# A transformer block on one core: the turn's order changed on all engines, the key projection in another PSUM ring

## Chip, core and metric

One Trainium2 chip, one of its cores. Times are device microseconds of one execution. The engines are called here TensorE (PE in the views; PEld is its weight load), VectorE (DVE), ScalarE (ACT), GpSimd (POOL) and the sync engine (SP), which only issues transfers. Each engine runs its own instruction list in order; engines wait for each other on semaphores.

## The reference, cut to what matters

Sixteen batches of 256 tokens, width 256, all float32. Three residual sub-blocks follow each other, each on a layer norm of its input:

```python
q, k = xpos(hn @ wq, hn @ wk); v = hn @ wv                     # retention, 8 heads
R = (q @ k.T) * scale * decay_mask                             # causal
y = (silu(hn @ wg) * group_norm(R @ v)) @ wp
x = x + y
kk, vv = split((ctx @ W_src + b) * mask)                       # cross attention, ctx width 512
att = softmax(mask((xn2 @ W_tgt + b) @ kk.T))                  # 8 heads, 256 keys
x = x + concat(xn2, att @ vv) @ W_out + b
w, experts = softmax(top2(silu(xn3 @ rw1 + b) @ rw2 + b))      # router, 8 experts, hidden 512
x = x + xn3 + sum(w * expert(xn3))
```

## The kernel before

The kernel has two phases. Phase one runs the retention, the cross attention and the router on one batch after the other and scatters each token's row to the slots of its two experts in HBM. Phase two (from 906 us of the profile) runs 72 tiles of 128 rows through the experts; the change doesn't touch it.

Phase one is a software pipeline of turns. Turn `i` works on three batches at once: the retention of batch `i` (names with `r_`), the cross attention of batch `j = i - 1` (`x_`) and the router of batch `k = i - 2` (`z_`). A prologue does the retention of batch 0; turns 1 to 15 are full (turn 1 without a router part), turn 16 (`turn(B)`) has no retention part and also splits expert weights, and a last one has only the router. There is a function `turn` for each engine, with that engine's steps in an order written out by hand; a step has the same name on several engines (`r_g` on TensorE makes the gate product, on ScalarE its tanh; `r_gate` on VectorE finishes it).

Most products are float32 split in two parts ("high", made by ScalarE, and "low", the rest, made by VectorE or GpSimd as a difference), so `product` issues three matmuls for each chunk. These are the dense products: `r_qk`, `r_v`, `r_g` (projections of the retention), `x_q`, `x_k`, `x_v` (projections of the cross attention; `x_k` has 24 matmuls, `x_v` 12 for each half of the tokens), `x_out`. The light ones are score products with 32 rows of contraction (`r_scores` in groups of three, three and two heads, `x_scores`), transposes (`x_probs` turns the probabilities of two heads), products with 8 columns (`r_var`, `z_lg`, `z_rank`) and with narrow outputs (`r_out`, `x_u`).

PSUM has eight banks: a ring of three for the `r` items of a batch, one of four for the `x` items, one bank for the `z` items. `R_ITEMS`, `X_ITEMS` and `Z_ITEMS` name in order the engine that reads each item last, and an item waits for the last reader of the item that held its bank before (`r_free`, `x_free`, `z_free`). Each ring's items must be made in the order of their numbers. So the order of steps on TensorE and these lists go together.

Chains between engines that matter below:

- `x_x2` (VectorE: residual and statistics), `root(j, 2)` (GpSimd: a power of -0.5), `x_norm3` (VectorE), and behind it in VectorE's list `r_low`, which `r_qk` of the next turn needs.
- `r_scores` (TensorE), `r_decay` (VectorE: times the decay mask), `r_out` (TensorE), `r_sq` (ScalarE: squares), `r_var` (TensorE, then VectorE), `groups` (GpSimd: a power and two parts), `r_gt` (TensorE), `r_rb`, `r_y` (VectorE), `x_y` (TensorE).
- `x_scores`, `x_max` (VectorE), `x_exp` (ScalarE), `x_probs` (TensorE; copied out by VectorE for odd heads and ScalarE for even ones), `x_u`.
- `z_lg` (TensorE), `z_route`, `z_pick` (VectorE), `z_rank` (TensorE), `z_slots` (VectorE), `scatter` (GpSimd: four indirect transfers).
- `context` (SP: the next batch's context), `high_context` (ScalarE), `low_context` (GpSimd), `x_k` (TensorE).

## Time and profile before

| | us |
|---|---|
| runs (three) | 1205.23, 1206.46, 1206.49; median 1206.46 |
| profiled execution, its own time | 1204.2 |
| its span, first to last instruction | 1202.4 |
| phase one, with prologue and tables | 0 to 906 |
| phase two | 906 to 1202 |
| TensorE busy in the span | 1043.9 (87%) |
| VectorE, ScalarE, GpSimd busy | 757.5, 530.4, 417.4 |

The time of an execution is 1.8 us above its span. A busy TensorE is one with a matmul under way, not one at its peak. The granted clock is a share of 2.4 GHz: 1.00 is 2.4 GHz and 0.50 is 1.2 GHz, and a value between them is a mean over a stretch with both. A row of a timeline merges equal neighbours ("x16") and gives start and length; what stands in brackets is idle time of the engine just before it and who ended it.

### The profile page before, as it was taken

How to read it: one execution, taken by the hardware profiler on the slowest of the kernel's cores; microseconds unless marked ns; L12 is line 12 of the kernel's file. 1: busy time of each engine (PE TensorE's matmuls, PEld its weight loads, DVE VectorE, ACT ScalarE, POOL GpSimd, SP SyncE). 2: the span in 40 equal slices, each digit the busy share in tenths (PEclk: the TensorE clock that was granted, in tenths of full speed). 3: DMA queues.
4: the chain of work that ended last, by engine and by line, in shares of the span. 5: the costliest groups of instructions: out<-in, count | busy, mean ns of one | idle time of the engine just before them, and what ended most of it. 6: DMA issues, size and time to landing. Idle time of an engine off the chain costs nothing.

```text
span 1202.4 us, 28841 instructions
## 1 busy us (share of the span) xinstructions
PE 1043.9 (87%) x8640; PEld 917.6 (76%) x8641; DVE 757.5 (63%) x2131; ACT 530.4 (44%) x1368; POOL 417.4 (35%) x370
## 2 busy tenths in 40 slices
PE   4689899998989899898998989988528999999994
PEld 3578788887878777787887878877417999999993
DVE  6466767667676776766767666675783444444441
ACT  2243635445354443635436354453714444444442
POOL 1213243242432424234142432424141444433343
PEclk8699998999999999999989999999858999999997
DMA  5110101101011010110101011004422444444442
GB/s 181 63 32 7 35 29 47 39 18 39 26 48 39 18 39 26 39 41 26 39 18 39 26 48 39 18 32 189 146 64 52 72 68 69 70 66 70 70 70 27
DMA packets 45998, 62.71 MB, mean 52 GB/s; under 512 B 7792, under 2 KB 38528, under 8 KB 45840
## 3 DMA queue, kind: packets, MB, share of 16 engines
q1 hardware_dynamic: 31376, 43.78, 11.6%
q0 software_dynamic: 14016, 18.01, 9.3%
q10 hardware_dynamic: 576, 0.53, 0.1%
q8 instruction: 17, 0.28, 0.1%
q14 instruction: 13, 0.11, 0.0%
HBM read 38.78 MB, written 23.48 MB: 52 GB/s over the span
## 4 chain that ended last, share of the span: by engine, by line
PE 47%; DVE 25%; issue 11%; POOL 6%; ACT 6%; DMA 3%; DVEq 1%; POOLq 0%; SPq 0%; ACTq 0%
PE psum L538 39%; DVE R L1023 3%; ACT pr L1517 3%; DVE nmx L1084 3%; POOL rstd L1707 3%; PE psum L901 2%; PE psum L555 2%; DVE stats L966 2%; POOL rot_a L1712 2%; DVE xn L975 2%; DVE pT L1096 2%; DMA out<-yo,yi 2%; PE psum L882 1%; POOL veps L1705 1%; PE psum L720 1%
## 5 line engine op out<-in xcount | busy, mean ns | idle before, releaser
L1799 POOL DMA_INDIRECT out<-yo,yi x72 | 111.6, 1549 | 187.0 <-DMA out<-yo,yi 152.7
L1517 ACT ACTIVATE pr<-psum,nmx 128x256 f32<-128x256 f32 x256 | 118.7, 487 | 64.8 <-DVE nmx L1084 64.8
L1728 POOL TENSOR_TENSOR ctx_l<-ctx_raw,ctx_h 128x1024 fp32r<-128x1024 f32 x16 | 38.0, 2377 | 256.1 <-ACT ctx_h L1503 256.1
L538 PE MATMUL psum<-w,xT 128*128 x432 | 120.3, 415 | 0.4 <-DVE xT L1393 0.4
L538 PE MATMUL psum<-w,hT 128*128 x864 | 120.0, 288 | 0.2 <-issue 0.2
L538 PEld LDWEIGHTS psum<-w,hT 128*128 128x128 f32 x864 | 106.9, 189 | 0.7 <-issue 0.7
L1084 DVE TENSOR_REDUCE nmx<-psum 128x2 f32<-128x512 f32 x128 | 79.4, 684 | 38.6 <-PE psum L538 38.6
L1398 DVE TENSOR_TENSOR hT<-psum,hT 128x512 fp32r<-128x512 f32 x72 | 49.8, 691 | 77.1 <-ACT hT L1663 77.1
L538 PEld LDWEIGHTS psum<-w,xT 128*128 128x128 f32 x432 | 77.2, 192 | 14.3 <-issue 0.8
L720 PE MATMUL psum<-ident,pr 128*128 128x128 f32 x512 | 84.8, 335 | 3.1 <-ACT pr L1517 3.1
L1663 ACT ACTIVATE hT<-psum 128x512 fp32r<-128x512 f32 x72 | 43.1, 599 | 93.9 <-PE psum L901 93.9
L1751 POOL DMA_INDIRECT slot_in<-xn,posu x64 | 64.9, 1014 | 51.9 <-DVE posu L1200 34.8
L720 PEld LDWEIGHTS psum<-ident,pr 128*128 128x128 f32 x512 | 73.4, 172 | 8.1 <-ACT pr L1517 4.5
L1705 POOL TENSOR_SCALAR veps<-mv 128x2 f32<-128x2 f32 x48 | 15.6, 326 | 180.8 <-DVE mv L970 175.4
L538 PE MATMUL psum<-qT,kT 32*128 32x256 f32 (+1 forms) x768 | 50.0, 311 | 28.4 <-DVE gate L1016 25.6
L1393 DVE TENSOR_TENSOR xT<-psum,xT 128x256 fp32r<-128x256 f32 x72 | 30.6, 425 | 67.2 <-ACT xT L1653 67.1
L538 PE MATMUL psum<-R,vc 128*64 128x256 f32 (+1 forms) x512 | 54.7, 360 | 18.3 <-DVE R L1023 18.3
L538 PEld LDWEIGHTS psum<-qT,kT 32*128 32x128 f32 x768 | 43.6, 216 | 30.9 <-DVE gate L1016 27.2
L1023 DVE TENSOR_TENSOR R<-psum,DM 128x384 f32<-128x384 f32 x128 | 63.7, 549 | 4.7 <-PE psum L538 4.4
L1712 POOL TENSOR_TENSOR rot_a<-rot_a,sq 128x512 f32<-128x512 f32 x32 | 47.3, 1477 | 55.2 <-DVE sq L1004 55.2
L538 PEld LDWEIGHTS psum<-R,vc 128*64 128x64 f32 x512 | 40.5, 148 | 29.9 <-DVE R L1023 21.4
L538 PE MATMUL psum<-w_p,gate 128*128 128x256 f32 x256 | 58.1, 380 | 0.3 <-DVE xc L1131 0.3
(211 smaller groups left out, 2632.4 us busy)
## 6 DMA issues: line engine op xcount, KB each, us to landing
xt<-slot_in SPq DMA_DIRECT2D x72, 130.0 KB, 2.1
ctx_raw<-in_ctxT SPq DMA_DIRECT2D x16, 512.0 KB, 3.4
w<-in_ew SPq DMA_DIRECT2D x16, 512.0 KB, 7.1
xa<-in_x SPq DMA_DIRECT2D x16, 256.0 KB, 3.7
out<-xc SPq DMA_DIRECT2D x16, 256.0 KB, 2.2
mrow<-in_maskrow SPq DMA_DIRECT2D x16, 128.0 KB, 3.6
out<-yo,yi POOLq DMA_INDIRECT x72, 3.8
pr<-in_wsT SPq DMA_DIRECT2D x1, 1024.0 KB, 9.8
```

The source lines that it names most:

```text
L538: return nc.tensor.matmul(o, l, r, start=first, stop=last)
L720: last = nc.tensor.transpose(xbank(n)[:, (s * KD + g) * P:(s * KD + g + 1) * P], pr[:, g * HPG + r, s * P:(s + 1) * P], ident[:])
L1023: V.tensor_tensor(R[:, h, :], rbank(R_S[h])[:, 0:SC], DM[:, h, :], ALU.mult).then_inc(r_by_dve, 1)
L1084: V.tensor_reduce(nmx[:, t, r::HPG], xbank(n).rearrange("p (g s) -> p g s", g=KD), AX.X, ALU.max, negate=True).then_inc(nmx_s, 1)
L1398: V.tensor_tensor(hT[:, slot, 1, :], psum[:, 4 + slot, :], hT[:, slot, 0, :].bitcast(f32), ALU.subtract).then_inc(hT_lo, 1)
L1517: ins = A.activation(pr[:, h, :], xbank(n)[:, g * T:(g + 1) * T], ACT.Exp, bias=nmx[:, t, h:h + 1], accum_out=rsum[:, t, h:h + 1])
L1663: A.activation(hT[:, slot, 0, :], psum[:, 4 + slot, :], ACT.Copy).then_inc(hT_hi, 1)
L1707: G.tensor_tensor(rstd[:, n, :], veps[:, n, :], mhalf[:, 0:TPB], ALU.pow).then_inc(rstd_s[n], 1)
L1712: G.tensor_tensor(rot_a[:, t, :], rot_a[:, t, :], rot_b[:, t, :], ALU.add).then_inc(rot, 1)
L1728: G.tensor_tensor(ctx_l[:].rearrange("p c s -> p (c s)"), ctx_raw[:].rearrange("p c s -> p (c s)"), ctx_h[:].rearrange("p c s -> p (c s)") ...
L1751: G.indirect_dma_start(slot_in[:, :], bass.IndirectOffsetOnAxis(ap=posu[:, t, k:k + 1], axis=0), xn3[:, t, :], None).then_inc(scattered, 16)
L1799: G.indirect_dma_start(out[:, :], bass.IndirectOffsetOnAxis(ap=yi[:, k:k + 1], axis=0), yo[:, k, :], None, compute_op=ALU.add).then_inc(ad ...
```

## The change

- The order of steps in a turn is rewritten on TensorE, VectorE and ScalarE, and in part on GpSimd. On TensorE the four `x_probs` in a row become pairs between the score groups; `x_k` (24 matmuls) comes between `x_scores(j, 1)` and `r_out`; `r_out` is cut in two halves, and `z_lg` and the second gate product `r_g(i, 1)` stand between them; `z_r1` comes later; `x_v(i, 0)` of the next turn's cross attention moves from the start of the next turn to the end of this one, and `r_gt` and `r_rb` each move one place ahead.
- `x_k` uses a bank of the `r` ring (item 16, `R_NK`), and the numbers of all later items shift; the `x` ring loses that item and has a free place.
- VectorE: score decays come ahead of routing; `x_k` comes earlier; `z_slots`, `z_pick` and `r_norm1b` come later. ScalarE: `high_context` moves between two `x_probs`, `z_r1` and `r_g(i, 1)` come later. GpSimd: `groups` comes ahead of the four transfers of `scatter`, and `bias_x1` ahead of `low_context`.
- `x_out(j, 0)` waits for the low part of `uT` only at its third chunk.
- In turn 16 the splitting of expert weights 1 to 3 on ScalarE stands together behind `x_v(j, 1)`. The prologue is reordered in the same manner; there the split of `w_s` is made on VectorE before the first decays.

No product, copy or transfer is added or taken out.

```diff
-R_ITEMS = (["dve"] * 4 + ["dve"] * 2 + ["act"] * 2 + ["dve"] + ["dve"] * 8 + ["dve"] * 3 + ["act"]
-           + [None] + ["dve"] * 2)
-(R_XT, R_QK, R_G, R_QT, R_KT, R_V, R_S, R_O, R_VAR, R_GT, R_RB) = (
-    0, 1, (3, 8), 4, 5, (6, 7), (9, 10, 11, 12, 13, 14, 15, 16), 17, 19, 20, 22)
+R_ITEMS = (["dve"] * 4 + ["act"] + ["dve"] * 2 + ["act"] + ["dve"] * 8 + ["dve"] * 5 + ["act"] + ["dve"] * 2)
+(R_XT, R_QK, R_G, R_V, R_QT, R_KT, R_S, R_NK, R_O, R_VAR, R_GT, R_RB) = (
+    0, 1, (3, 18), (4, 7), 5, 6, (8, 9, 10, 11, 12, 13, 14, 15), 16, (17, 19), 20, 21, 22)
```

The turn on TensorE:

```diff
                 if r: r_xt(i)
-                if x: x_v(j, 0)
                 if x: x_y(j)
                 if z: z_t3(k)
                 if r: r_qk(i)
-                if z: z_r1(k, 0)
-                if x: x_t2(j)
-                if z: z_r1(k, 1)
                 if r: r_g(i, 0, 0)
                 if r: r_g(i, 0, 1)
-                if x: x_q(j)
-                if r: r_qkt(i)
-                if x: x_v(j, 1)
+                if x: x_t2(j)
                 if r: r_v(i, 0, 0)
                 if r: r_v(i, 0, 1)
+                if x: x_q(j)
+                if x: x_v(j, 1)
+                if r: r_qkt(i)
                 if x: x_scores(j, 0)
                 if r: r_v(i, 1, 0)
                 if r: r_v(i, 1, 1)
+                if z: z_r1(k, 0)
+                if z: z_r1(k, 1)
+                if r: r_scores(i, R_TRIOS[0])
+                if x: x_probs(j, 0, 0)
+                if x: x_probs(j, 0, 1)
+                if r: r_scores(i, R_TRIOS[1])
+                if x: x_probs(j, 0, 2)
+                if x: x_probs(j, 0, 3)
+                if r: r_scores(i, R_TRIOS[2])
+                if x: x_scores(j, 1)
+                if r: x_k(i)
+                if r: r_out(i, 0)
+                if z: z_lg(k)
                 if r: r_g(i, 1, 0)
                 if r: r_g(i, 1, 1)
-                if z: z_lg(k)
-                if r: r_scores(i, R_TRIOS[0])
-                for h in range(4):
-                    if x: x_probs(j, 0, h)
+                if x: x_probs(j, 1, 0)
+                if x: x_probs(j, 1, 1)
+                if r: r_out(i, 1)
+                if x: x_probs(j, 1, 2)
+                if x: x_probs(j, 1, 3)
                 if z: z_rank(k)
-                if r: r_scores(i, R_TRIOS[1])
-                if x: x_scores(j, 1)
-                if r: r_scores(i, R_TRIOS[2])
-                if r: r_out(i)
-                for h in range(4):
-                    if x: x_probs(j, 1, h)
                 if r: r_var(i)
                 if x: x_u(j)
                 if x: x_rb(j)
-                if r: x_k(i)
+                if r: x_v(i, 0)
                 elif x: pe.drain().then_inc(x_filled, 1)
+                if r: r_gt(i)
                 if x: x_out(j, 0)
-                if r: r_gt(i)
+                if r: r_rb(i)
                 if x: x_out(j, 1)
-                if r: r_rb(i)
```

The turn on VectorE:

```diff
                 if x: x_max(j, 0, range(4))
                 if x: x_values(j)
+                if r: r_decay(i, R_TRIOS[0])
+                if x: x_probs(j, 0, 1)
+                if r: r_decay(i, R_TRIOS[1])
+                if x: x_probs(j, 0, 3)
+                if r: r_decay(i, R_TRIOS[2])
+                if x: x_max(j, 1, range(4))
+                if z: z_r1(k)
+                if r: x_k(i)
+                if more: r_norm1a(i + 1)
+                if z: z_route(k)
+                if r: r_z(i, 0)
                 if r: r_gate(i, 1)
-                if z: z_route(k)
-                if r: r_decay(i, R_TRIOS[0])
                 if z: z_pick(k)
-                if x: x_probs(j, 0, 1)
-                if x: x_probs(j, 0, 3)
-                if r: r_decay(i, R_TRIOS[1])
-                if x: x_max(j, 1, range(4))
-                if r: r_decay(i, R_TRIOS[2])
-                if z: z_slots(k)
-                if more: r_norm1a(i + 1)
-                if more: r_norm1b(i + 1)
                 if x: x_rinv(j)
                 if x: x_probs(j, 1, 1)
+                if r: r_z(i, 1)
                 if x: x_probs(j, 1, 3)
+                if z: z_slots(k)
                 if last: low_weights(1, 3)
-                if r: r_z(i)
                 if r: r_var(i)
+                if more: r_norm1b(i + 1)
                 if x: x_u(j)
-                if r: x_k(i)
-                elif x: dve.drain().then_inc(x_by_dve, 1)
```

The turn on ScalarE:

```diff
                 if x: x_exp(j, 0, 0)
                 if x: x_exp(j, 0, 1)
                 if r: r_v(i, 1)
                 if x: x_exp(j, 0, 2)
-                if r: r_g(i, 1)
                 if x: x_exp(j, 0, 3)
-                if z: z_route(k)
                 if x: x_probs(j, 0, 0)
+                if r: high_context(i)
                 if x: x_probs(j, 0, 2)
-                if r: high_context(i)
+                if z: z_r1(k)
                 for h in range(4):
                     if x: x_exp(j, 1, h)
-                if r: r_sq(i)
+                if r: r_sq(i, 0)
+                if z: z_route(k)
+                if r: r_g(i, 1)
                 if x: x_probs(j, 1, 0)
+                if r: r_sq(i, 1)
                 if x: x_probs(j, 1, 2)
...
                 if x: x_u(j)
+                if r: x_v(i, 0)
+                elif x: act.drain().then_inc(x_by_act, 1)
                 if r: high_k(i)
                 if r: r_gt(i)
```

The turn on GpSimd:

```diff
                 if r: rotate(i)
+                if x: bias_x1(i - 1)
                 if r: low_context(i)
-                if x: bias_x1(i - 1)
                 if not isinstance(i, int) or i < B - 1: root(i + 1, 0)
+                if r: groups(i)
                 if z: scatter(i - 2)
-                if r: groups(i)
                 if r: low_keys(i)
                 if x: root(i - 1, 2)
```

## Rows read from the trace of the kernel before

**Rows 1.** Page, busy time, share of the span and instructions of each engine.
```profile
PE 1043.9 (87%) x8640; PEld 917.6 (76%) x8641; DVE 757.5 (63%) x2131; ACT 530.4 (44%) x1368; POOL 417.4 (35%) x370
```

**Rows 2.** Windows by turn and phase: length, busy time by engine, clock, DMA.
```profile
core 0: us, PE busy (x) PEld busy (x) DVE busy (x) ACT busy (x) POOL busy (x), PEclk, DMA share, GB/s
357.00:408.00 51.00, 46.23 (x423) 40.62 (x423) 35.86 (x98) 23.30 (x66) 18.43 (x18) 0.97 0.10 34
...
561.00:613.00 52.00, 48.55 (x422) 42.68 (x423) 36.04 (x98) 23.29 (x66) 18.41 (x19) 0.90 0.10 33
...
818.00:860.00 42.00, 32.57 (x259) 26.97 (x256) 25.41 (x71) 21.02 (x60) 10.56 (x12) 0.85 0.59 220
```

**Rows 3.** Windows, one full turn in three stretches, columns as above.
```profile
366.27:391.98 25.71, 23.03 (x169) 20.09 (x169) 18.31 (x40) 12.11 (x33) 5.21 (x6) 1.00 0.14 46
391.98:408.23 16.25, 14.07 (x168) 12.61 (x168) 13.92 (x51) 9.12 (x31) 6.59 (x6) 0.89 0.02 8
408.23:417.37 9.14, 9.14 (x89) 7.93 (x89) 3.74 (x9) 2.12 (x4) 6.64 (x6) 1.00 0.12 44
```

**Rows 4.** Timeline of TensorE: key projection, first router logits, head groups, two sets of transposes.
```profile
359.46 0.39 PE L538 MATMUL psum<-ctx_h,w_s 128*128 128x256 f32 x1
...
362.32 0.28 PE L538 MATMUL psum<-ctx_h,w_s 128*128 128x256 f32 x1
...
389.49 0.95 PE L538 MATMUL psum<-w_r,r 128*128 128x8 f32 x8
391.98 0.91 PE L538 MATMUL psum<-qT,kT 32*128 32x256 f32 x18 [1.54 <-DVE gate L1016]
392.82 3.21 PE L720 MATMUL psum<-ident,pr 128*128 128x128 f32 x16
...
403.76 1.97 PE L720 MATMUL psum<-ident,pr 128*128 128x128 f32 x16
```

**Rows 5.** Windows of 1 us in the same turn, columns as above.
```profile
394.10:395.10 1.00, 1.00 (x7) 1.00 (x6) 0.98 (x5) 0.07 (x1) 0.00 (x0) 0.50 0.00 0
...
404.10:405.10 1.00, 1.00 (x11) 1.00 (x10) 0.13 (x2) 1.00 (x3) 0.59 (x2) 1.00 0.00 0
```

**Rows 6.** Groups of VectorE in one turn: count, busy, mean ns, idle before.
```profile
L1016 DVE SCALAR_TENSOR_TENSOR gate<-gate,psum 128x512 f32<-128x512 f32 x2 | 1.4, 682 | 1.3 <-ACT gate L1466 1.3
L1029 DVE TENSOR_TENSOR gate<-psum,gate 128x512 f32<-128x512 f32 x2 | 1.3, 680 | 0.0
...
L1063 DVE SCALAR_TENSOR_TENSOR rot_a<-psum,b_k,mrow 128x256 f32<-128x256 f32 x2 | 0.9, 476 | 0.0
...
L1147 DVE SCALAR_TENSOR_TENSOR r<-r1th,r 128x512 f32<-128x512 f32 x1 | 0.7, 680 | 0.0
...
L1061 DVE TENSOR_SCALAR neg<-mrow 128x256 bf16<-128x256 f32 x1 | 0.3, 294 | 0.8 <-PE psum L538 0.8
```

**Rows 7.** Timeline of VectorE: first instruction of the slots, and what follows them.
```profile
402.05 0.16 DVE L1189 TENSOR_TENSOR row<-psum,run 128x16 f32<-128x16 f32 x1
...
403.09 0.75 DVE L966 BATCH_NORM_STATS2 stats<-xa 128x6 f32<-128x256 f32 x2
```

**Rows 8.** Timeline of VectorE at a turn's start: norm, then low part.
```profile
370.69 0.74 DVE L975 TENSOR_SCALAR xn<-xc,mv,rstd 128x256 f32<-128x256 f32 x2 [1.35 <-POOL rstd L1707]
371.34 0.69 DVE L989 TENSOR_TENSOR xnT<-psum,xnT 128x512 fp32r<-128x512 f32 x1
```

**Rows 9.** Timeline of GpSimd: first of four scatter transfers, then the groups.
```profile
405.62 1.08 POOL L1751 DMA_INDIRECT slot_in<-xn,posu  x1 [0.18 <-issue]
...
410.52 2.94 POOL L1716 TENSOR_TENSOR grt<-gvt,mhalf 128x16 f32<-128x16 f32 x1
```

**Rows 10.** Lines L1751 and L1716: duration ns min/median/max, first and last start.
```profile
L1751 POOL DMA_INDIRECT slot_in<-xn,posu x64: 957/962/1777, 149.4 to 896.8; - x64
...
L1716 POOL TENSOR_TENSOR grt<-gvt,mhalf x16: 2900/2936/4883, 48.9 to 818.1; 128x16 f32<-128x16 f32 x16
```

**Rows 11.** Timeline of TensorE in the prologue.
```profile
54.51 0.60 PE L642 MATMUL psum<-ident,gr_parts 128*16 128x128 f32 x2 [5.90 <-POOL gr_parts L1722]
```

More of the change, by code:

```diff
@@ L847, in _ @@
             r_g(0, 0, 1)
+            pe.wait_ge(const_lo, C_V)
+            r_v(0, 0, 0)
+            r_v(0, 0, 1)
             r_qkt(0)
[L849 to L852 removed]
+            r_v(0, 1, 0)
+            r_v(0, 1, 1)
+            for trio in R_TRIOS:
+                r_scores(0, trio)
+            pe.wait_ge(const_lo, C_S)
+            x_k(0)
+            r_out(0, 0)
             r_g(0, 1, 0)
             r_g(0, 1, 1)
[L855 to L857 removed]
+            r_out(0, 1)
             pe.wait_ge(ld["const"], CONSTS * 16)
             r_var(0)
+            x_v(0, 0)
+            pe.drain().then_inc(x_filled, 1)
             r_gt(0)
[L861 to L863 removed]
             pe.wait_ge(sel_s, 2)
@@ L1292, in _ @@
             low_const(C_V, w_vc[:], vc_raw)
+            r_gate(0, 0)
+            r_low_qk(0)
             dve.wait_ge(ld["decay"], 2 * 16)
```

145 lines of the change are left out of this document (67 added, 78 removed).

## Prediction

> **What bounds the kernel now.** I read the page first, then windows by phase, then the waits inside one turn. TensorE is busy 1043.9 of 1202.4 us [rows 1], so only its waits and its clock can be won back. Phase two is untouched, which leaves phase one. There the windows by turn show one pattern: a full turn takes 51.1 us (366.27 to 417.37, the three stretches of [rows 3] added up) and has TensorE busy 46.2 and VectorE busy 36.0.
>
> I cut a turn where its steps hand over. The first stretch, from `r_xt` to the first score group, takes 25.71 us with 2.68 of TensorE idle. The second, to the products of `x_u`, takes 16.25 with 2.18 idle and the only clock below 1.00, a mean of 0.89. The third takes 9.14 and has no idle time [rows 3]. In the middle one VectorE is busy 13.92 of 16.25 us: here VectorE sets the pace, and TensorE waits for banks that VectorE empties. The largest single wait is 1.54 us before the first score group, for the bank that the second gate product holds until VectorE's `r_gate` [rows 4]. Right behind it the clock is at 0.50, its 1.2 GHz level; ten microseconds later, among transposes of the same kind, it is at 1.00 [rows 5]. The same sixteen transposes take 3.21 us at the low level and 1.97 at the high one [rows 4]: a loss of 1.24 us on TensorE.
>
> How much of the loss is on the path? Two of the fifteen turns have a much longer low stretch: the mean clock of one is 0.90, not 0.97, yet it takes 52 us, not 51 [rows 2]. So most of it hides behind VectorE, and I credit the clock itself with nothing of its own.
>
> **The change part by part.** No work is added or removed, so a turn changes by what is moved across the two cuts and by which waits come or go. One turn, all at the high clock:
>
> First stretch. `x_v(j, 0)`, the second gate product and `z_lg` leave it. `x_k` is 24 matmuls in 3.0 us (359.46 to the end of the last step at 362.44, one matmul each 0.12) [rows 4]; `x_v` for half the tokens and a gate product have 12 each, so 1.5 us each; `z_lg` takes 0.95 [rows 4]. That is 3.95 us. The old idle 2.68 [rows 3] goes too: the wait for `r_gate(1)` because the first group no longer needs that bank, the one for rotated keys because `x_v(j, 1)` now runs meanwhile. New waits: with 1.5 us of `x_v` gone from the start, TensorE has only `r_xt` and `x_y` to do (some 3.9 us) while statistics, `root(j, 2)`, `x_norm3` and `r_low` run. VectorE's norm starts 4.42 us after `r_xt` and `r_low` ends at 5.76 [rows 8]; `r_rb` now comes ahead of `x_out(j, 1)`, which lets `r_y` (two of the size of `r_z`'s 0.68 [rows 6]) run under it, and brings `r_low` to about 5.0. TensorE loses 0.6 there. Before the first group it waits about 0.3 for ScalarE's copy of `r_v(i, 1)`, which stands behind two `x_exp`; I add 0.2 for small ones. 25.7 - 3.95 - 2.7 + 1.1 = 20.2 us.
>
> Second stretch. VectorE decides it. Its busy time there was 13.92 [rows 3]. Out go `z_slots` (1.0, 402.05 to 403.09 [rows 7]), `r_norm1b` (0.7, as the norm in [rows 8]) and the 0.2 us of `r_z` that lay before the cut. In come both `r_z` (1.3), `r_gate(1)` (0.7), `z_r1` (0.7) and `x_k` (0.3 and 0.9) [rows 6]. That makes 15.9. The old stretch had 2.33 us of VectorE not busy; the 1.3 of it spent waiting for GpSimd (as long as before the norm in [rows 8]) goes with `r_norm1b`, which leaves 1.0 of small gaps. VectorE now starts 0.9 after TensorE (length of the first group [rows 4]), waits about 0.45 for the second group, 0.25 for `x_scores(j, 1)` and 0.3 for ScalarE's tanh. 15.9 + 1.0 + 1.9 = 18.8 us; 18.9 with the last hand-over to `x_u`. TensorE has 14.07 - 1.24 + 3.0 + 1.5 + 0.95 = 18.3 to do [rows 3, 4], so both are full, VectorE by a little more. The pairs of transposes between score groups cost nothing because they lie under the decays: without that cover they are 2 us.
>
> Third stretch. `x_k` leaves (3.0), `x_v(i, 0)` comes (1.5). New is that `r_gt` has less in front of it. VectorE now makes `z_slots` ahead of `r_var`; `groups` then takes 2.94 us [rows 9] and about 0.7 for its two parts. Counted from the start of `x_u`: `r_var` at 1.1, `r_gt` possible at 4.9, and TensorE is there at 3.95. A wait of 0.95. Before, `groups` stood behind the four scatter transfers (405.62 to 410.5 [rows 9]) and `x_k` hid it. 9.14 - 3.0 + 1.5 + 0.95 = 8.6 us. The context's transfer starts at the same step, `x_v(j, 1)`, and now has some 10 us until `x_k`; I cost it at nothing.
>
> New turn: 20.2 + 18.9 + 8.6 = 47.7, against 51.1: 3.4 us less. Moving the four transfers behind `groups` puts 4.9 us of GpSimd [rows 9] ahead of `low_keys` and `root(j, 2)`, and they end just when the statistics come. I take off 0.4 for that and use 3.0 a turn. Bounds for this queue: 0, if it ends in time, and 3.3, if each of the four takes the longest 1.78 us in place of 0.96 [rows 10]; I stay near the low end because the median is 0.962 [rows 10]. Bounds for `groups`: 0, and 1.9 more if it takes the 4.88 seen once in place of 2.94 [rows 10]; I take 2.94, the median.
>
> Fifteen turns (1 to 15) give 45 us. Prologue: TensorE idles 5.9 us for the first `groups` [rows 11]; `x_k(0)` now lies before it and `x_v(0, 0)` beside it, and the decays start about a microsecond sooner. Bounds 1 and 6; I take 2.5. Turn 16: its window has 9.4 us of TensorE idle in 42 [rows 2], and with the retention gone both orders wait on ScalarE and VectorE; `x_scores(j, 1)` comes sooner, but `z_lg` now stands ahead of the last transposes. I take 0, between -3 and +3.
>
> Sum: the profiled execution took 1204.2; 1204.2 - 45 - 2.5 = 1156.7. The median of the runs shown is 2.3 above the profiled execution, so about 1159 us.
>
> **The Trainium skill against the trace.** On GpSimd's transfers the trace shows 0.962 us as a median and 1.777 at most [rows 10]. The Trainium skill, "SBUF — State Buffer", section "SBUF: two separate sides", says that a transfer issued from GpSimd can't have its descriptors written while VectorE runs an operation that takes both ports; the new place of `scatter` is beside VectorE's norms. By it the rival on GpSimd's queue below would hold, at up to its 3.3 us a turn, and the sum would be 1156.7 + 15 x 2.9 = 1200. On the clock the trace shows transposes at both levels [rows 5]. The Trainium skill, "TensorE: Matmul & The Clock Gate", section "Part 4: PE-mode transpose", says that transposes don't count as TensorE work in the same way; by it the new run of scores and transposes could bring the low clock, the rival that ends slower, and the sum up to 1236. The trace agrees only in part, with 1.00 among transposes.
>
> **The rivals.** *Another queue gives it back* (0.26): GpSimd's transfers delay `root(j, 2)`, or VectorE's long middle stretch loses a further microsecond or two in waits. For it: 18.8 of 18.9 us are spoken for on VectorE. Against it: it needs several transfers at their longest. With 1.5 us a turn left, 1204.2 - 22.5 - 2.5 = 1179.
>
> *The clock falls and stays low through the key projection* (0.10): the new light run, from the first score group to `x_k`, is 6.5 us with 1.3 of waits. If the low level lasts through `x_k` it takes 6.0 and not 3.0, on a path without slack, and the turn is where it was; that is the point from which it decides. If it lasts through `r_out`, `z_lg` and the gate product as well, the gate product adds 1.5 (12 matmuls at twice 0.12) and I add 0.8 for the other two: 15 turns at +2.3, with the 2.5 of the prologue, make about 1236, slower. Against it: before, the low level came after 1.54 us in one piece, and the new waits are spread.
>
> *No change* (0.04): VectorE's total of 36.0 us is the same and another wait takes each place: 1206.
>
> *TensorE becomes the only bound* (0.02): 46.2 - 1.2 of work without waits, 45 us a turn; 15 x 6.1 = 92 us less, 1112.
>
> **How the numbers follow.** The forecast has 0.58: 2.2 to 4.0 us a turn, so 1142 to 1171 by the profiled execution. It and the first rival make it faster, with the last: 0.86. A median of this kernel can tell about 0.2%, 2.4 us, from no change: within that 0.04, slower 0.10. The range from 1138 to 1195 leaves out the slow case, the unchanged one and a few in a hundred below.
>
> **What would show it.** Right: turns of about 48 us; no wait of TensorE for `r_gate` before the first group; a wait of about 1 us at `r_gt` for GpSimd; VectorE without gaps from the first decay to `r_var`; clock 1.00 through `x_k`. Wrong: a clock of 0.50 in `x_k`; `x_norm3` waiting much over 1.35 us for GpSimd, with transfers in front of its `root`; a new wait for `x_k`'s context; a turn 16 longer by more than 3 us.

## The result, and the profile after

| | before | after |
|---|---|---|
| median, us | 1206.47 | 1190.66 |
| runs | 1205.23 to 1207.84 | 1190.3 to 1191.51 |
| profiled execution and its span | 1204.2, 1202.4 | 1191.51, 1189.7 |
| a full turn (median of eleven) | 51.11 | 50.04 |

The ratio is 0.9877, 95% interval 0.9863 to 0.989: 1.2% faster, clear of the noise and inside the range, but by 15.8 us where 47 were forecast. A turn is measured here and below on TensorE, from one start of the eight transposes of the rotated queries and keys to the next, and the number is the median of the eleven that end in turns 4 to 14 of one profile.

The page of after, busy times and the chain of work that ended last (the line for before's busy times is in [rows 1]):

```profile
PE 1043.2 (88%) x8640; PEld 894.8 (75%) x8641; DVE 786.1 (66%) x2131; ACT 530.9 (45%) x1368; POOL 415.8 (35%) x370
...
PE 51%; DVE 20%; POOL 11%; issue 10%; ACT 3%; DMA 3%; DVEq 1%; SPq 0%; POOLq 0%; ACTq 0%
PE psum L537 46%; POOL slot_in L1764 4%; POOL grt L1729 3%; DVE R L1033 3%; PE psum L911 2%; DVE xn L985 2%; DVE pT L1106 2%; DMA out<-yo,yi 2%; PE psum L892 1%; PE psum L554 1%; DVE xn L1080 1%; POOL rstd L1720 1%; DVE stats L976 1%; POOL k2T L1749 1%; DVE xb L1060 1%
```

Two things stand out. TensorE's busy time is what it was, and VectorE's is 28.6 us longer although it does the same instructions. The same shows in one turn, here of before and of after (columns as in [rows 2]):

```profile
381.57:432.68 51.11, 46.21 (x424) 40.64 (x424) 35.99 (x98) 23.36 (x66) 18.44 (x18) 0.97 0.10 34
```

```profile
376.02:426.04 50.02, 46.23 (x425) 39.12 (x424) 37.86 (x97) 23.38 (x67) 18.64 (x18) 1.00 0.10 34
```

TensorE is busy for the same 46.2 us, at a clock of 0.97 before and of 1.00 after. The second thing: GpSimd is on 11% of the last chain, with its scatter transfers (`slot_in`) and the power of `groups` (`grt`) ahead of everything else it does.

Windows of after, a turn in the three stretches of [rows 3], columns as there:

```profile
360.58:381.94 21.36, 19.68 (x138) 16.20 (x136) 17.21 (x35) 8.07 (x20) 8.72 (x10) 1.00 0.20 68
381.94:401.34 19.40, 18.61 (x213) 16.37 (x212) 16.46 (x53) 12.34 (x41) 3.31 (x3) 1.00 0.00 0
401.34:410.60 9.26, 7.95 (x77) 6.55 (x78) 4.17 (x11) 2.97 (x6) 6.60 (x6) 1.00 0.08 29
```

The clock is 1.00 throughout, where [rows 3] had 0.89 in the middle. The stretches are 1.16, 0.5 and 0.66 us longer than the 20.2, 18.9 and 8.6 worked out. Timeline of TensorE in the same turn, the instructions with a wait in front (the brackets):

```profile
365.24 0.66 PE L554 MATMUL psum<-ident,xn 128*128 128x128 f32 x4 [0.61 <-DVE xn L985]
...
370.91 0.65 PE L554 MATMUL psum<-ident,xn 128*128 128x128 f32 x4 [0.53 <-DVE xn L985]
...
377.47 0.62 PE L537 MATMUL psum<-k2T,q2T 32*128 32x256 f32 x12 [0.41 <-DVE q2T L1086]
...
384.42 0.91 PE L537 MATMUL psum<-qT,kT 32*128 32x256 f32 x18 [0.55 <-DVE R L1033]
...
406.67 0.38 PE L641 MATMUL psum<-ident,gr_parts 128*16 128x128 f32 x2 [1.31 <-POOL gr_parts L1735]
```

They are `z_t3` (waits for `x_norm3`), `x_t2` (for `x_norm2`), `x_scores(j, 0)`, the second score group and `r_gt` (for `groups`). The wait of [rows 4] for `gate` is gone. VectorE and GpSimd at the turn's start, timelines of after:

```profile
364.45 0.73 DVE L985 TENSOR_SCALAR xn<-xc,mv,rstd 128x256 f32<-128x256 f32 x2 [1.67 <-POOL rstd L1720]
...
369.07 1.71 DVE L985 TENSOR_SCALAR xn<-xb,mv,rstd 128x256 f32<-128x256 f32 x2
...
372.23 0.69 DVE L1121 TENSOR_TENSOR t2T<-psum,t2T 128x512 fp32r<-128x512 f32 x1 [0.19 <-ACT t2T L1502]
372.84 1.10 DVE L1152 TENSOR_TENSOR xc<-xc,xn 128x512 f32<-128x512 f32 x1
```

```profile
361.06 0.96 POOL L1764 DMA_INDIRECT slot_in<-xn,posu  x1 [0.30 <-issue]
362.04 1.28 POOL L1749 TENSOR_TENSOR k2T<-rot_a,k2T 128x512 fp32r<-128x512 f32 x1
363.27 0.25 POOL L1718 TENSOR_SCALAR veps<-mv 128x2 f32<-128x2 f32 x1
363.61 0.73 POOL L1720 TENSOR_TENSOR rstd<-veps,mhalf 128x2 f32<-128x2 f32 x1
...
369.17 1.45 POOL L1725 TENSOR_TENSOR rot_a<-rot_a,sq 128x512 f32<-128x512 f32 x1
...
372.11 1.28 POOL L1725 TENSOR_TENSOR rot_a<-rot_a,sq 128x512 f32<-128x512 f32 x1 [1.49 <-DVE sq L1014]
```

The root of the third norm stands right behind the last transfer and `low_keys`, with no gap of 0.1 us or more: GpSimd is late, not its input. It is late by some 0.3 us: the norm waits 1.67 us, and in [rows 8], where GpSimd had been idle ahead of the root, it waited 1.35. And two of VectorE's steps that lie beside GpSimd's additions of `rotate` are stretched: `x_norm2` (two instructions, one for each half of the tokens) to 1.71 us and `z_sum` to 1.10. In before, `rotate` only began after `x_norm2`, and the two took 0.73 and 0.69 us (VectorE and GpSimd, timelines of before):

```profile
373.96 0.69 DVE L1142 TENSOR_TENSOR xc<-xc,xn 128x512 f32<-128x512 f32 x1
375.56 0.73 DVE L975 TENSOR_SCALAR xn<-xb,mv,rstd 128x256 f32<-128x256 f32 x2 [0.91 <-POOL rstd L1707]
```

```profile
377.64 1.28 POOL L1712 TENSOR_TENSOR rot_a<-rot_a,sq 128x512 f32<-128x512 f32 x1 [2.11 <-DVE sq L1004]
```

Three theories come out of this. *GpSimd's line*: from `r_var` over `groups`, four transfers and `low_keys` to `root(j, 2)`, GpSimd's queue sets the turn. *The shared port*: `x_norm2` beside `rotate` costs 0.5 to 1.0 us a turn. The rival, *TensorE's own work*: it was sized too small, and taking waits away only moves them.

The ends of phase one differ too. The first full turn starts 1.6 us earlier than before, turn 16 15.8 us earlier, phase two 12.3 us earlier: the tail lost 3.4 us.

### The profile page after: what moved, and what is told of

The parts are those of the page before. It is cut to its first block, busy times and chain, and to the rows that moved or that the text cites. A ratio compares the mean times of both kernels' runs of the same rounds, so it can differ in the third digit from the quotient of the medians.

```text
span 1189.7 us, 28896 instructions
## 1 busy us (share of the span) xinstructions
PE 1043.2 (88%) x8640; PEld 894.8 (75%) x8641; DVE 786.1 (66%) x2131; ACT 530.9 (45%) x1368; POOL 415.8 (35%) x370
## 4 chain that ended last, share of the span: by engine, by line
PE 51%; DVE 20%; POOL 11%; issue 10%; ACT 3%; DMA 3%; DVEq 1%; SPq 0%; POOLq 0%; ACTq 0%
PE psum L537 46%; POOL slot_in L1764 4%; POOL grt L1729 3%; DVE R L1033 3%; PE psum L911 2%; DVE xn L985 2%; DVE pT L1106 2%; DMA out<-yo,yi 2%; PE psum L892 1%; PE psum L554 1%; DVE xn L1080 1%; POOL rstd L1720 1%; DVE stats L976 1%; POOL k2T L1749 1%; DVE xb L1060 1%
## 5 line engine op out<-in xcount | busy, mean ns | idle before, releaser
L1729 POOL TENSOR_TENSOR grt<-gvt,mhalf 128x16 f32<-128x16 f32 x16 | 46.7, 2917 | 117.1 <-DVE gvt L1046 117.1
L537 PEld LDWEIGHTS psum<-w,xT 128*128 128x128 f32 x432 | 76.7, 191 | 14.2 <-issue 0.8
L1718 POOL TENSOR_SCALAR veps<-mv 128x2 f32<-128x2 f32 x48 | 10.9, 226 | 189.9 <-DVE mv L980 179.8
L719 PE MATMUL psum<-ident,pr 128*128 128x128 f32 x512 | 70.9, 282 | 1.4 <-ACT pr L1526 1.4
L554 PE MATMUL psum<-ident,xn 128*128 128x128 f32 x192 | 32.3, 293 | 39.4 <-DVE xn L985 39.4
L537 PEld LDWEIGHTS psum<-qT,kT 32*128 32x128 f32 x768 | 38.2, 189 | 36.6 <-DVE R L1033 26.0
L537 PE MATMUL psum<-qT,kT 32*128 32x256 f32 (+1 forms) x768 | 44.8, 287 | 23.8 <-DVE R L1033 17.4
L719 PEld LDWEIGHTS psum<-ident,pr 128*128 128x128 f32 x512 | 57.1, 143 | 7.1 <-issue 2.6
L554 PEld LDWEIGHTS psum<-ident,xn 128*128 128x128 f32 x192 | 21.7, 146 | 48.8 <-DVE xn L985 38.4
```

The costliest lines, as they stand in the source:

```text
L537: return nc.tensor.matmul(o, l, r, start=first, stop=last)
L554: last = nc.tensor.transpose(bank[:, c * T + t * P:c * T + (t + 1) * P], src[:, t, c * P:(c + 1) * P], ident[:])
L719: last = nc.tensor.transpose(xbank(n)[:, (s * KD + g) * P:(s * KD + g + 1) * P], pr[:, g * HPG + r, s * P:(s + 1) * P], ident[:])
L1729: G.tensor_tensor(grt[:].rearrange("p t h -> p (t h)"), gvt[:].rearrange("p t h -> p (t h)"), mhalf[:], ALU.pow).then_inc(grt_s, 1)
```

## The experiments

All but e13 start from the changed kernel, and none leaves work out. The turn is the sharper measure: executions of the changed kernel on another chip spread from 1190.1 to 1200.5 (e12 below), in good part since the clock of the first turns differs from one to the next (windows of e12 and after, 82.5 to 92 us, clock 0.50 and 1.00):

```profile
82.50:92.00 9.50, 9.34 (x82) 8.60 (x83) 6.29 (x12) 3.48 (x12) 2.36 (x1) 0.50 0.00 1
```

```profile
82.50:92.00 9.50, 8.58 (x116) 7.65 (x112) 7.69 (x15) 5.70 (x22) 2.38 (x1) 1.00 0.02 4
```

The turn itself came out at 50.04 in after and at 50.20 in e12, the same kernel, so a difference of under 0.2 us a turn says nothing.

| | median us | ratio to before, 95% | turn us |
|---|---|---|---|
| changed kernel | 1190.66 | 0.9863 to 0.989 | 50.04 |
| e12 changed kernel again | 1194.37 | 0.9871 to 0.9929 | 50.20 |
| e1 `rotate` behind `x_norm2` | 1175.06 | 0.9731 to 0.978 | 49.33 |
| e2 `r_var` ahead of `z_slots` | 1179.28 | 0.9759 to 0.9818 | 49.07 |
| e3 0.75 us more ahead of the root | 1198.1 | 0.9928 to 0.9963 | 50.73 |
| e8 the same, where GpSimd is idle | 1193.74 | 0.9874 to 0.9909 | 50.20 |
| e4 scatter ahead of `groups` | 1305.65 | 1.079 to 1.0843 | 58.28 |
| e5 scatter in the next turn | 1180.95 | 0.9775 to 0.9817 | 49.41 |
| e7 `r_low` ahead of `x_norm3` | 1183.76 | 0.98 to 0.9837 | 49.41 |
| e6 last turn in its old order | 1186.13 | 0.9814 to 0.9852 | 50.22 |
| e11 transposes grouped again | 1214.26 | 1.006 to 1.0115 | 51.60 |
| e14 second set grouped again | 1193.23 | 0.9872 to 0.9926 | 50.12 |
| e13 before, transposes spread | 1241.48 | 1.0281 to 1.033 | 53.66 |
| e9 e1, e2 and e7 together | 1155.11 | 0.9563 to 0.9592 | 47.33 |
| e10 e9, e5 and e6 together | 1145.01 | 0.9458 to 0.9504 | 46.93 |

### e1: the rotation's additions wait for the second norm

```diff
-            def rotate(b):
+            def rotate(b, x):
+                if x: pool.wait_ge(xn_s[1], TPB * b)
                 for t in range(TPB):
```

> Base is the changed kernel, 1190.7 us, a steady turn of 50.05 us. GpSimd's rotation additions of a turn wait for VectorE's second normalisation, so that the two no longer overlap; nothing is left out. Shared-port theory (the normalisation takes 1.71 us instead of the 0.73 of its neighbours because GpSimd's addition runs beside it): it takes 0.73 again, the transposes of its output start 0.5 to 1.0 us earlier, TensorE's 0.53 us wait there goes, the turn falls by 0.5 to 1.0 us, the time to 1176 to 1183. Rival (TensorE's own work is the turn, or GpSimd's line at the turn's end sets it): the normalisation gets shorter, the wait moves on, and the time stays within 3 us of 1190.7.

1175.06 us, a little below what I expected; turn 49.33: 0.71 less. VectorE and GpSimd in e1, timelines:

```profile
365.54 0.73 DVE L985 TENSOR_SCALAR xn<-xb,mv,rstd 128x256 f32<-128x256 f32 x2
```

```profile
366.45 2.55 POOL L1726 TENSOR_TENSOR rot_a<-rot_a,sq 128x512 f32<-128x512 f32 x2 [0.95 <-DVE xn L985]
```

The norm is back at 0.73 us, TensorE's wait at `x_t2` is gone, and the turn is shorter by a little more than that wait. The additions now run one behind the other after the norm, and TensorE's transposes of their result don't wait for them. That the norm is stretched by the addition beside it, and that this costs the turn 0.7 us, is shown. That a shared port is the reason is the reading that fits; it is taken up below.

### e2: the variances ahead of the slots

```diff
-                if z: z_slots(k)
-                if last: low_weights(1, 3)
                 if r: r_var(i)
+                if z: z_slots(k)
+                if last: low_weights(1, 3)
```

> Base is the changed kernel, 1190.7 us. VectorE writes the variances before it computes the slots instead of after, so that GpSimd's groups start 1.0 us earlier; nothing is left out. GpSimd-line theory (from the variances over groups, scatters, low half of the keys to the third root, this line sets the turn): TensorE's wait of 1.31 us for the groups' reciprocals falls to 0.3 to 0.5, the third root comes 0.5 to 1.0 us earlier, the turn falls by 0.8 to 1.0 us, the time to 1175 to 1179. Rival (TensorE's own work is the turn): the wait reappears at another product, within 3 us of 1190.7.

1179.28 us, at the upper end of what I expected; turn 49.07: 0.97 less. In e2 no wait of 0.1 us or more is left in front of `r_gt`; `z_t3` and `x_t2` wait a little longer than in after (TensorE, timeline of e2):

```profile
361.92 0.66 PE L554 MATMUL psum<-ident,xn 128*128 128x128 f32 x4 [0.77 <-DVE xn L985]
...
367.74 0.65 PE L554 MATMUL psum<-ident,xn 128*128 128x128 f32 x4 [0.69 <-DVE xn L985]
```

1.31 us went at one place and 0.32 came back at these two. TensorE's own work, then, is not all that holds the turn at 50.

### e3 and e8: more work on GpSimd, ahead of the root and where it is idle

```diff
+                if x: idle_ops()          # e3; four tensor_scalar of 128x2
                 if x: root(i - 1, 2)
...
+                if x and r: idle_ops()    # e8
                 if r: groups(i)
```

> Base is the changed kernel, 1190.7 us. Four more scalar additions of 2 elements a partition stand on GpSimd ahead of the third root of a turn, on a scratch tile that nobody reads: some 1.0 us more (0.25 us each). GpSimd-line theory: the third normalisation starts 1.0 us later and the turn grows by 0.7 to 1.0 us, the time by 11 to 16 us, to 1201 to 1207. Rival (the line is not on the path, TensorE's own work is): the wait of the third normalisation grows by 1.0 us and the time by under 3 us.

> Base is the changed kernel, 1190.7 us. The same four scalar additions of 2 elements stand on GpSimd ahead of the groups, where it is idle for 7 us, instead of ahead of the third root. GpSimd-line theory: within 2 us of 1190.7. If mere work on GpSimd beside VectorE costs time, the time grows by several us here too, and the run with the additions ahead of the third root says nothing of the line.

The four additions took 0.75 us together (not the 1.0 I expected) at either place. Ahead of the root the turn grew by 0.69 us, to 50.73, just under the 0.7 to 1.0 I expected; ahead of `groups` by 0.16, which is what e12 shows without any edit. The medians, 1198.1 and 1193.74, are 7.4 and 3.1 above the changed kernel, where I had 11 to 16 and at most 2; e12, with no edit at all, is 3.7 above. VectorE's third norm in e3 and in e8:

```profile
366.19 0.74 DVE L986 TENSOR_SCALAR xn<-xc,mv,rstd 128x256 f32<-128x256 f32 x2 [2.36 <-POOL rstd L1721]
```

```profile
364.55 0.73 DVE L986 TENSOR_SCALAR xn<-xc,mv,rstd 128x256 f32<-128x256 f32 x2 [1.68 <-POOL rstd L1721]
```

So each 0.1 us on GpSimd ahead of `root(j, 2)` is 0.07 (against e8) to 0.09 (against after) on the turn: at this place GpSimd's queue is on the path with next to no slack, and work on GpSimd as such costs nothing that can be told from e12.

### e4: one part undone, the scatter ahead of the groups

```diff
-                if r: groups(i)
                 if z: scatter(i - 2)
+                if r: groups(i)
```

> Base is the changed kernel, 1190.7 us. One part undone: GpSimd issues the four scatters ahead of the groups, as in the kernel before; all else as changed. What the prediction held of this part (5 us of transfers stand ahead of the groups and their end is what TensorE's transposes of the reciprocals wait for): TensorE's wait there grows from 1.31 to about 6 us, the turn by 4 to 5 us, the time to 1250 to 1265. Rival (the products of the output hide it, or the third root, which keeps its place, was the bound anyway): the turn grows by under 1.5 us, under 1213.

1305.65 us, slower than the kernel before by 8.2%, and beyond what I expected. GpSimd and TensorE in e4, timelines, and two windows, one from inside the wait to 7.2 us behind it and one behind that:

```profile
449.45 1.32 POOL L1764 DMA_INDIRECT slot_in<-xn,posu  x1 [0.30 <-issue]
...
452.05 2.95 POOL L1729 TENSOR_TENSOR grt<-gvt,mhalf 128x16 f32<-128x16 f32 x1
```

```profile
455.80 0.59 PE L641 MATMUL psum<-ident,gr_parts 128*16 128x128 f32 x2 [6.68 <-POOL gr_parts L1735]
```

```profile
453.00:463.00 10.00, 7.20 (x32) 6.69 (x33) 1.30 (x3) 0.37 (x1) 3.64 (x4) 0.51 0.00 0
463.80:465.00 1.20, 1.20 (x7) 1.07 (x6) 1.00 (x4) 0.57 (x1) 0.00 (x0) 1.00 0.00 0
```

The wait is 6.68 us, 5.37 more than in after, as expected. The rest of the 8.2 us is the clock: behind 6.7 us without a matmul TensorE does the output products at 0.51, and a turn's products take 49.6 us in place of 46.2. (Half a microsecond comes back in the waits ahead of the norms' transposes.) That I had left out of the expectation. Of the parts that were undone here, this swap costs the most.

### e5: the scatter taken out of the line

```diff
+            def stage(b):                                  # ScalarE, behind x_probs(j, 1, 2)
+                act.wait_ge(xn_s[2], TPB * (b + 1))
+                act.wait_ge(scattered, 16 * TOPK * TPB * b)
+                A.activation(xs[:, :, 0:D], xn3[:, :, 0:D], ACT.Copy).then_inc(xs_s, 1)
...
                 if x: bias_x1(i - 1)
+                if late: scatter(i - 3)                    # GpSimd, from xs
                 if r: low_context(i)
```

> Base is the changed kernel, 1190.7 us. ScalarE copies the normalised rows into a tile of their own and the routing columns are written there, so that GpSimd issues a batch's four scatters in the middle of the next turn instead of between the groups and the third root; nothing is left out (one of two equal tiles of ones is shared to make room). GpSimd-line theory: the third root runs as soon as its statistics are there, 0.5 us earlier than now, so the third normalisation starts at least 0.5 us earlier and the turn falls by 0.4 to 0.6 us, the time to 1181 to 1185. Rival (TensorE's own work is the turn): within 3 us of 1190.7. Should the transfers' issue disturb VectorE in the middle of the turn, the time grows instead.

1180.95 us, turn 49.41: 0.63 less, just above what I expected. The root now runs when its statistics are there: the norm's wait is 1.34 us, as in [rows 8], and no transfer stands ahead of the root. VectorE and TensorE (`r_gt`, then `z_t3`) in e5, timelines:

```profile
358.14 0.74 DVE L987 TENSOR_SCALAR xn<-xc,mv,rstd 128x256 f32<-128x256 f32 x2 [1.34 <-POOL rstd L1729]
```

```profile
350.66 0.38 PE L643 MATMUL psum<-ident,gr_parts 128*16 128x128 f32 x2 [1.03 <-POOL gr_parts L1744]
...
358.94 0.66 PE L556 MATMUL psum<-ident,xn 128*128 128x128 f32 x4 [0.29 <-DVE xn L987]
```

So only half of the 0.63 is what the edit was made for: the wait at `z_t3` falls by 0.32 us (0.61 to 0.29). The other 0.28 comes at `r_gt` (1.31 to 1.03), where VectorE's `r_var` comes a little sooner; why is not shown. The price of the queue ahead of the root is thus 0.3 us a turn.

### e7: the wait filled instead

```diff
                 if x: x_x2(j)
+                if more and r: r_low(i + 1)
                 if x: x_norm3(j)
...
                 if x: x_y(j)
-                if z: z_t3(k)
                 if r: r_qk(i)
+                if z: z_t3(k)
```

> Base is the changed kernel, 1190.7 us. VectorE subtracts the low half of the next turn's transposed rows ahead of the third normalisation, in the 1.67 us in which it waits for the third root, and TensorE transposes the normalised rows of the router after the query and key product instead of before it; nothing is left out. GpSimd-line theory: TensorE no longer waits for the third root, its query and key product starts about 0.9 us earlier, and the turn falls by 0.5 us (the second normalisation, the next bound, gains 0.5) to 0.9 us, the time to 1177 to 1183. Rival (TensorE's own work is the turn): within 3 us of 1190.7.

1183.76 us, just above what I expected; turn 49.41, at the lower end of it. TensorE no longer waits at `z_t3`, but at the second norm it waits 1.05 us where it was 0.53:

```profile
367.01 0.65 PE L554 MATMUL psum<-ident,xn 128*128 128x128 f32 x4 [1.05 <-DVE xn L985]
```

The next thing late is the stretched `x_norm2` of e1. Taken over a turn, TensorE's waits fall by only 0.1 us; the rest of the 0.63 is in its busy time, 45.75 us in place of 46.2. So e7 is no price of GpSimd's queue.

### e6: the router of the last turn in its old order

```diff
-                if z: z_r1(k)
+                if z and not last: z_r1(k)      # VectorE, behind x_max(j, 1)
...
+                if last: z_r1(k)                # VectorE, ahead of x_q(j)
```

(The same is done for `z_lg`, `z_rank`, `z_route`, `z_pick` and `z_slots` on the three engines.)

> Base is the changed kernel, 1190.7 us. Only in the last turn (no retention) the router's steps stand where the kernel before has them, on TensorE, VectorE and ScalarE, and one split of weights stands one step later on ScalarE; nothing is left out. If that turn's 2.6 us of loss come from the router's hidden layer standing behind the second maxima on VectorE: TensorE's 3.14 us wait ahead of the logits goes and the time falls by 2 to 3 us, to about 1188. If they come from the clock in the last stretch or from the new place of the value projection: within 1 us of 1190.7.

1186.13 us. From the first product of turn 16 (`x_y`) to the first tile of phase two it takes 77.5 us in e6's profile, 82.6 in after's and 77.1 in before's: 5.1 us are back, more than the 2 to 3 I expected (the tail had lost 5.4 from there on; that 3.4 showed is because 2.0 us of value projection had left this turn). TensorE in after and in e6, timelines, the logits and the last value product of the turn:

```profile
839.15 1.73 PE L537 MATMUL psum<-w_r,r 128*128 128x8 f32 x8 [3.14 <-DVE r L1157]
...
845.77 3.67 PE L537 MATMUL psum<-pT,v 128*32 128x256 f32 x32 [0.65 <-DVE pT L1106]
```

```profile
835.17 1.74 PE L537 MATMUL psum<-w_r,r 128*128 128x8 f32 x8
...
851.56 2.37 PE L537 MATMUL psum<-pT,v 128*32 128x256 f32 x32 [0.53 <-DVE pT L1110]
```

The two turns start at 810.36 and 819.11, so the value product comes 3.0 us sooner in its turn and takes 1.3 less; the wait of 3.14 us is gone. The clock differs too (the last value product above, and `x_q`'s products, 2.93 us in after and 1.69 in e6), so the 5.1 us are the price of the order with the clock that it brings.

### e11, e14 and e13: the spreading of the transposes

The edit of e11 on TensorE; e14 has its second half alone, and e13 brings the pairs into the kernel before (there `r_out` is cut in halves, and `z_rank` and `x_scores(j, 1)` each move one place back).

```diff
-                if x: x_probs(j, 0, 0)            # e11; the second set likewise behind r_out(i, 1)
-                if x: x_probs(j, 0, 1)
+                for h in range(4):
+                    if x: x_probs(j, 0, h)
                 if r: r_scores(i, R_TRIOS[1])
-                if x: x_probs(j, 0, 2)
-                if x: x_probs(j, 0, 3)
                 if r: r_scores(i, R_TRIOS[2])
```

> Base is the changed kernel, 1190.7 us. The four transposes of each half of the probabilities stand together again on TensorE, as in the kernel before, instead of in pairs between score and value products (VectorE and ScalarE in the order that fits); all else as changed, nothing left out. If spreading the transposes is what keeps the clock at 1.00 through the turn: the clock falls to 0.50 for a stretch of each turn, as it did in the kernel before in the stretch that holds the first four, and the turn grows by 1.0 to 2.5 us, the time to 1206 to 1228. Rival (the clock is kept by the removal of the long waits, not by the spreading): clock 1.00, the turn within 0.7 us either way, 1180 to 1201.

> Base is the changed kernel, 1190.7 us. Only the second four sets of transposes stand together again, behind the second value products; the first stay spread. With both grouped the stretch at 0.50 lay right behind the second set, in most turns. If the second set with the variances' small products behind it lowers the clock by itself: 0.50 in most turns and a turn of 51 to 51.6 us, 1204 to 1214. If it takes both sets, with the 1.11 us wait that the first left: clock 1.00, a turn of about 50, 1188 to 1195.

> Base is the kernel before, 1206.5 us, a turn of 51.1 us, with one part of the change alone: the transposes of the probabilities stand in pairs between score and value products on TensorE, VectorE and ScalarE in the order that fits; nothing is left out. If the spreading by itself keeps the clock at 1.00: no stretch at 0.50 in a steady turn, and, since a turn of the kernel before with 6.8 us more at the low level was only 0.9 us longer, 0.4 to 1.0 us less a turn, 1191 to 1200. If the 1.54 us wait ahead of the first score group, which stays, is what lowers the clock there: 0.50 remains for 3.4 us a turn, the time within 5 us of 1206.5.

e11: 1214.26 us. Its turns are of three kinds (windows of three turns, and 6 us inside the second):

```profile
231.61:283.22 51.61, 47.28 (x426) 40.50 (x425) 38.13 (x97) 23.35 (x67) 18.46 (x18) 0.97 0.10 33
283.22:336.19 52.97, 48.80 (x425) 41.92 (x424) 37.98 (x97) 23.34 (x67) 18.61 (x18) 0.94 0.10 32
386.15:436.12 49.97, 45.80 (x425) 39.14 (x424) 37.88 (x97) 23.34 (x67) 18.62 (x18) 1.00 0.10 34
...
295.00:301.00 6.00, 6.00 (x45) 5.68 (x42) 3.94 (x7) 3.75 (x16) 0.00 (x0) 0.50 0.00 0
```

At a clock of 1.00 the grouped turn is as short as the spread one. What grouping costs is the clock alone, 1.6 us for a mean of 0.97 and 3.0 for 0.94. The low stretch lies in `x_scores(j, 1)` and `x_k`, behind the first set of sixteen transposes and a wait of 1.11 us: this is the rival "the clock stays low through the key projection", which the spreading keeps away. In e14, with the second set alone grouped, the turn is 50.12 and the clock 1.00. So the second set alone doesn't do it: the first has to be grouped, which also makes the wait of 1.11 us (0.55 in after). The first set alone was not tried. My expectation for e14 put e11's low stretch behind the second set; it lies behind the first. TensorE in e11 (the first set, then the wait, ahead of the window above) and in e14 (the second set, at the length of the high level), timelines:

```profile
289.98 1.97 PE L719 MATMUL psum<-ident,pr 128*128 128x128 f32 x16
...
293.89 0.68 PE L537 MATMUL psum<-qT,kT 32*128 32x256 f32 x7 [1.11 <-DVE R L1029]
```

```profile
302.24 1.97 PE L719 MATMUL psum<-ident,pr 128*128 128x128 f32 x16
```

e13 is the kernel before with this part alone, and was expected to gain or to stay. It lost 3%. Windows of e13, a turn, and then from the first score group on:

```profile
396.85:449.60 52.75, 49.26 (x424) 42.52 (x424) 36.11 (x98) 23.14 (x66) 18.41 (x18) 0.90 0.10 32
...
407.27:408.30 1.03, 1.03 (x20) 0.96 (x21) 0.73 (x9) 0.14 (x2) 0.00 (x0) 1.00 0.00 0
408.80:418.80 10.00, 9.45 (x91) 8.02 (x91) 8.27 (x25) 3.75 (x12) 3.59 (x2) 0.51 0.00 0
```

The clock falls behind the 1.54 us wait of [rows 4], which stays in this kernel, and then is low for 10 us, where the 0.89 over 16.25 us of [rows 3] makes some 3.6 in the kernel before. The loss is the clock's: TensorE's waits in this turn are 3.5 us, less than the 4.9 of before, and its busy time is 49.3 in place of 46.2. Scores, transposes, second scores and value products follow each other there without a dense product, but so they do in the kernel before, so this doesn't tell why the stretch is longer. Spreading by itself is a loss; in the changed order, with `x_k` and the gate product among the light products and the wait gone, it is a gain. Which of the two makes the difference wasn't tried. Both sides of my expectation were wrong.

### e9, e10 and e12: together

e9 has the edits of e1, e2 and e7, e10 those of e5 and e6 besides, and e12 none.

> The changed kernel (1190.7 us, turn 50.04 us) with three of the edits tried alone: the rotation additions behind the second normalisation (turn 49.33 alone), the variances ahead of the slots (49.0 alone), the low half of the rows ahead of the third normalisation (49.41 alone). Nothing is left out. If the three waits stand one behind the other on the path (GpSimd-line and shared-port theories both right): they add, 0.7 + 1.0 + 0.6 = 2.3 us, or 2.8 with the 1.05 us wait that the last edit alone left at the second transposes; a turn of 47.2 to 47.7, the time 1149 to 1156. Rival (each removes the same slack, and TensorE's own work of about 45.3 us plus other waits sets some 48.5): the sum falls short, a turn of 48.5 or more, 1165 or more.

> The three edits with the staged scatters and the last turn's old order besides; nothing is left out. With the third normalisation no longer waited for by TensorE, the staged scatters should add little (0 to 0.3 us a turn), the last turn 2 to 4 us: 1143 to 1152. If the staged copy on ScalarE or the transfers in the middle of the turn get in the way: up to 3 us slower than the three edits alone.

> The changed kernel as it is, on the same chip as the three beside it: 1190.7 us by every theory, within 3 us.

e9: 1155.11 us, turn 47.33. The three edits alone gave 0.71, 0.97 and 0.63, 2.31 in sum, and together 2.71: they add. The 0.4 more is most likely what e7 had left at `x_norm2`, though no run has e1 and e7 alone. e10: 1145.01 us, the fastest, 5.2% below before; its turn is 0.40 below that of e9, a little more than the 0 to 0.3 I expected for the staged scatters. Windows of e10, a turn:

```profile
345.50:392.43 46.93, 45.59 (x425) 39.27 (x424) 36.77 (x97) 23.68 (x67) 18.36 (x19) 1.00 0.13 36
```

TensorE is busy 45.59 of 46.93 us, and the waits of 0.1 us or more are three (0.41, 0.55, 0.15). There the rival is right: TensorE's own work is nearly all of the turn, but of one of 47 us, not of 50.

## Why the prediction was off, step by step

**What it had right.** The clock is 1.00 through `x_k`, the wait for `r_gate` is gone, TensorE waits at `r_gt` for `groups` (1.31 us for 0.95), `x_norm3` waits for GpSimd, and no new wait for the context is there. The term for GpSimd's queue ahead of `root(j, 2)`, 0.4 us, was about right too: the norm's wait grew by 0.32 (1.35 to 1.67), and e5 gave 0.32 back at `z_t3`.

**The step that failed** is the sum of a turn. It came to 47.7 us, or 48.1 as I credited it, 3.0 less than before; measured were 50.04, 1.07 less. In TensorE's terms the sum held 2.65 us of waits (3.05 with the 0.4 for the queue) and 45.05 of work; a turn of after has 3.79 and 46.25. Three terms make the 1.94 us between:

- *The second norm beside `rotate`*: no term. The change puts VectorE's first `r_rotate` ahead of `x_norm2`, so GpSimd's addition starts beside the norm. I moved the step at its price in the old place (0.73) and didn't ask what GpSimd would be doing beside it in the new one. TensorE waits 0.53 us for it; the price by e1 is 0.71 us a turn, 10.7 us in fifteen.
- *TensorE's own work*: I took 1.24 us off for the transposes at the low clock and put nothing in. The clock did come back, and the sixteen transposes of the first set, 3.21 us in [rows 4], take 1.09 and 1.09 in their two pairs. Yet the busy time stayed at 46.2 us: the other products take about a microsecond more in the new order, in small pieces, and why is not shown. The busy time is 45.6 in e10, so about half of the 1.2 us goes with the waits.
- *`groups` behind the slots*: I had seen that `z_slots` now stands ahead of `r_var` and counted a wait of 0.95 us. It was 1.31, so 0.36 was missing. The 0.97 of e2 is the price of the whole wait, most of which was in the sum.

These make 2.1 us; the other waits together are some 0.15 shorter than I had counted. That the turn of e9, 47.33, lies near my 47.7 is chance: e9 has none of the 0.95 at `r_gt` that the sum holds. By stretches, the first has 1.68 us of idle time where I had 1.1, the third 1.31 for 0.95, the middle 0.79 for 0.6. In the middle I had VectorE as the fuller engine, and that was wrong: it is busy 16.46 of 19.40 us (15.9 counted) and TensorE 18.61, though TensorE's waits there are for VectorE.

**The clock** I credited with nothing. As a gain over the old order that can't be told from these runs, but within the new order it decides: by e11 a turn that loses it is 1.6 us longer, more than the whole gain of 1.07.

**The sum closes.** Fifteen turns gave 14.2 us in the two profiles in place of 45 (30.8 missing), the prologue 1.6 for 2.5 (0.9), and turn 16 with the tail lost 3.4 where I had 0. 1156.7 + 30.8 + 0.9 + 3.4 = 1191.8, against 1191.5 measured. For turn 16 I named a cause, `z_lg` ahead of the last transposes, and priced it as even; e6 prices the router's order there at 5 us. My bound was 3, and a loss above it was one of my signs of being wrong. The upper end of the forecast, 1171, leaves out the prologue (1204.2 - 15 x 2.2 - 2.5 = 1168.7). The time lies inside the range only because the range was drawn to hold the first rival as well.

**The rivals.** The first, another queue gives it back, has the size about right: 1.9 us of the 3.0 a turn given back, where it had 1.5. Its mechanism is the smaller part: the transfers took their median, 0.962 us as in [rows 10], and delay the root by the 0.3 us that the forecast had counted, and the middle stretch is 0.5 us longer. On the lock between the two engines, the Trainium skill, "SBUF — State Buffer", section "SBUF: two separate sides", which I had weighed for the transfers, says more that bears on the norm: VectorE and GpSimd share a port pair as an exclusive lock; whichever starts first holds it for its whole instruction, and the other waits. The trace agrees: `x_norm2` 0.73 us alone and 1.71 beside an addition of 1.45, `z_sum`, with two operands from SBUF, 0.69 and 1.10, while `low_t2`, which reads PSUM, takes 0.69 beside one.

I had put the new place of the transfers beside VectorE's norms. In a full turn of after none stands there: VectorE's steps beside them read PSUM or make statistics, so after says nothing of what a norm would do to them. In e4 and e5 one transfer of each four lies beside a VectorE instruction with two operands in SBUF, and takes 1.32 and 1.22 us in place of 0.96. In e4 that is the transfer shown above, and this is VectorE beside it:

```profile
449.25 0.69 DVE L1132 TENSOR_TENSOR uT<-r1th,uT 128x512 fp32r<-128x512 f32 x1 [0.70 <-ACT uT L1545]
```

On the clock, the Trainium skill, "TensorE: Matmul & The Clock Gate", section "Part 4: PE-mode transpose", says that transposes don't count as TensorE work in the same way. The runs agree in part: e11 shows the low clock behind the first set of sixteen transposes, and e14 shows 1.00 at the second, as long.

**What stays open.** Why TensorE's other products take longer in the new order; why the low stretch of e13 is three times as long as that of the kernel before; and how much of the 1.07 us would be left of the change in a kernel whose clock never fell.

## What to carry to other kernels

When a step is moved, look up what the other engine will be doing beside it in its new place: here GpSimd's additions and VectorE's norm, worth 0.7 us a turn by a single wait. When an engine's list is reordered, put what another engine waits for ahead of what only has to be done (`r_var` ahead of `z_slots`, 1 us), and count a queue of transfers as work in line, at its median. Don't take a saving off the fullest engine's work without asking what the new order adds to it: here 1.2 us a turn were counted off that never came. A last, shorter turn deserves an order of its own: the one that suits the full turns cost it 5 us.

## What the runs showed of the hardware

- A norm of VectorE on SBUF operands (two instructions of 128x256) next to GpSimd's addition of two 128x512 tiles took 1.71 us in place of 0.73; an instruction that reads PSUM was not stretched (0.69 us).
- An indirect transfer takes GpSimd 0.96 us (median in before, after and e5), the first of four 1.08, with 0.30 between two; beside a VectorE instruction with two operands in SBUF it took 1.32 (e4) and 1.22 (e5).
- A wait of 6.7 us in front of TensorE cost some 3 us more than itself, by products at a clock of 0.51 behind it (e4).
- Light products ran at either level: at 0.51 for ten microseconds in e13, and for a much shorter stretch in the kernel before, with the same wait of 1.54 us ahead; sixteen transposes in a row ran at 1.00 in e14 and were followed by 0.50 in e11.
